# A stack of graph layers on one core: products of constants in TensorE's waits

## The chip, the core and the metric

The kernel runs on one core of a Trainium2 chip. A core has five engines with an instruction stream each: TensorE (matrix products and transposes), VectorE, ScalarE, GpSimd and SyncE. They meet only through semaphores. TensorE writes its products into PSUM, which has 8 banks of 512 fp32 columns in each of 128 partitions; VectorE and ScalarE read the banks and write to SBUF. The metric is the device time of one execution in microseconds. Before the change three runs took 831.81, 829.25 and 830.32 us: a median of 830.32 us.

## The reference

Four residual blocks work on x (2048 nodes, 128 channels) and one weighted adjacency matrix (2048 x 2048). The third is a graph U-Net, in which most of the waits lie:

```python
h = jnp.maximum(_layernorm(x), 0.0);  x = x + _L0_gnn_ref(h, adj)   # (adj.T @ h) / column sums
h = jnp.maximum(_layernorm(x), 0.0);  x = x + _L1_gnn_ref(h, adj, W, b)
h = jnp.maximum(_layernorm(x), 0.0);  x = x + _L2_gnn_ref(h, adj, ...)   # the U-Net below
h = jnp.maximum(_layernorm(x), 0.0);  x = x + _L3_gnn_ref(h, adj, weight)

x = _bn(relu(_gcn(x, adj, conv_w[0], conv_b[0])))
for i in range(1, 4):                        # down: 2048 -> 1024 -> 512 -> 256 nodes
    A2 = _augment(A)                         # (A + I) @ (A + I), zero diagonal
    score = tanh(x @ p / norm(p)); vals, perm = top_k(score, n // 2)
    x = x[perm] * vals[:, None];  A = A2[perm][:, perm]
    x = _bn(relu(_gcn(x, A, conv_w[i], conv_b[i])))
for i in range(3):                           # up: 256 -> 512 -> 1024 -> 2048 nodes
    x = res + zeros.at[perm].set(x)
    x = _bn(relu(_gcn(x, Aj, ...)))          # no relu in the last
```

`_gcn` multiplies the adjacency matrix, normed by node degrees, with x @ W; `_bn` norms every channel over all nodes.

## The kernel before

Each engine has its own program, written out by hand in the order in which it runs; nothing schedules it. The function for TensorE is the last one (L1279). Semaphores count: an instruction that depends on another engine waits until a count is reached. TensorE takes its instructions strictly in the order of the program, so that an instruction that waits holds up all behind it.

The class `Banks` (L39) plans who has which PSUM bank. Each stage is given a bank in the order of the program: the banks 0 to 3 for the sums of the large products, and 4 to 7 in turn for the rest. `wait_free(pe, stage, i)` makes TensorE wait until the user of that bank before this stage has read it; `filled` tells the reader that the bank is full, and `read` that it is free again.

The stages which the change touches are these. In all of them TensorE waits for another engine or for a transfer.

- **A pooling** (`pooling(l)`, L1528, levels 0, 1 and 2 with 2048, 1024 and 512 nodes) follows a graph convolution and its batch norm. TensorE waits for the batch norm (VectorE gathers moments, ScalarE applies them, L771) and multiplies the pooling vector with all nodes: the scores (L1535), in fp32, 512 nodes at a time. VectorE clamps them (L1121), and TensorE turns them into a column (L1540). Then comes the ranking. For each of the 16, 8 or 4 tiles of 128 nodes VectorE compares the tile's scores with those of the tiles behind it (L1137 to L1143, semaphore `cmp`), ScalarE sums the comparisons along a row (L784), and TensorE sums them along a column, by products with a column of ones (L1547, the bank of `rank`). With the ranks VectorE writes one-hot rows (L1162), from which TensorE computes the list of kept nodes (L1563, the bank of `perm`). In level 1 TensorE also transposes blocks of the matrix (`natural`) behind each of the first four tiles.
- **A gather** takes the kept rows of the matrix from HBM with indirect transfers that GpSimd issues (L569). In level 0 there are eight such row tiles of 1 MB; three buffers hold them, and the fourth is issued when TensorE has transposed the first (L599). VectorE adds the unit matrix to a tile that landed (L1176), TensorE transposes it into the four banks 4 to 7 (`sel_l0(rt)`, L1579), ScalarE and VectorE read them out as an fp16 pair (L829, L1183), and the product with the kept columns follows (L1606). In levels 1 and 2 `gathered` (L1649) transposes row tiles as they land, in fp32, and the product is L1669.
- **A step up** (L1674) transposes the output of a batch norm (`to_natural`, tiles `upnat`), which ScalarE and VectorE split into two fp16 parts (L868, L1253), places it by one-hot products (L1688) and goes into the next convolution (L1469, L1516). After the last one, `to_natural("unet_nat", ...)` (L1702) waits for the batch norm of 2048 nodes.

Two constants exist from the start: `ones16`, 128 x 128 fp16 ones, and `ident16`, the fp16 unit matrix.

Of the kernel before, what the change touches and what calls it, by code (L numbers as in the profile page):

```python
# [99 lines left out]
def graph_stack_kernel(nc, x, adj, sage_w, sage_b, conv_w, conv_b, pool_w, bn_g, bn_b, cat_w, out):  # L100
    ctx = ExitStack()
    with ctx:
# [5 lines left out]
        def sem(name):  # L108
            if name not in sems:
                sems[name] = ctx.enter_context(nc.semaphore(name))  # L110
            return sems[name]
# [1167 lines left out]
        def _(pe):  # L1279
            T = nc.tensor  # L1280

            def transposes(stage, q, src, n):
# [3 lines left out]
                    ins = T.transpose(aux(stage, q)[:, i * P:(i + 1) * P], src(i), ident[:, :])  # L1286
                bk.filled(ins, stage, q)

            pe.wait_ge(sem("consts"), 4)
            pe.wait_ge(sem("ones"), 3)  # L1290

# [236 lines left out]
            def pooling(l):  # L1528
                srow, cmp = scratch(l)[0:2]
                w = CW[l]  # L1530
                pe.wait_ge(*at("pool_b", l, 1))
                for q in range(QL[l]):
                    pe.wait_ge(*at("bn", l, q + 1))
# [8 lines left out]

                bk.wait_free(pe, f"rank{l}")
                for t in range(TL[l]):
                    pe.wait_ge(*at("cmp", l, cmps(l, t)))
                    for u in range(t, TL[l]):
                        ins = T.matmul(aux(f"rank{l}")[:, u:u + 1], cmp[t % 4][:, u * P:(u + 1) * P], ones_bf[:, :],  # L1547
                                       start=(t == 0 and u == 0), stop=(t == TL[l] - 1 and u == TL[l] - 1),
                                       skip_group_check=True)
                    if t < TL[l] - 1:  # L1550
                        ins.then_inc(sem("cmp_used"), 1)
                    else:
                        bk.filled(ins, f"rank{l}")
                    for rt, q in nat_in_pooling(l, t):
                        natural(l, rt, q)
# [62 lines left out]
                    step(15, stop=True)  # L1618

            for rt in range(4):  # L1620
                sel_l0(rt)
            sel_b0(0)
            for rt in range(4):
# [18 lines left out]
            for l in (1, 2, 3):  # L1642
# [11 lines left out]
                                   len(chunk_tiles(l, q)))  # L1654

                for rt in range(TL[l + 1]):
                    gathered("L", gst, rt)
                gathered("B", bst, 0)
                for rt in range(TL[l + 1]):
# [12 lines left out]
                features_transposed(l)  # L1672

            for g, l in ((3, 2), (4, 1), (5, 0)):  # L1674
                to_natural(f"upnat{l}", lambda q: pe.wait_ge(*at("bn", g, q + 1)), bn_out(g), l + 1)

                pe.wait_ge(*at("up_hi", l, QL[l + 1]))
# [21 lines left out]
                          (lambda: pe.wait_ge(sem("at_lo_back"), 64), both[2:])])  # L1699
                else:  # L1700
                    conv(g + 1, lambda q: bk.wait_read(pe, f"upin{l}", q))
            to_natural("unet_nat", lambda q: pe.wait_ge(*at("bn", 6, q + 1)), zT0, 0)  # L1702
            product("prod3", x_ready(3), None, [(lambda: None, both)], hooks={
                (0, c): [lambda c=c: h_transposed_chunk(3, 2 * c - 2), lambda c=c: h_transposed_chunk(3, 2 * c - 1)]
# [26 lines left out]
```

## Time and profile before

| | before |
|---|---|
| three runs, median | 830.32 us (829.25 to 831.81) |
| profiled execution, span from first to last instruction | 834.1 us |
| mean granted TensorE clock in it | 0.893 |
| TensorE busy, products | 707.6 us (85%) |
| VectorE, ScalarE, GpSimd busy | 305.6, 239.1, 138.0 us |

No other time of the profiled execution is recorded than its span; it is 3.8 us above the median of the runs, and durations read from it are used as they are. A timeline row gives the start in us from the first instruction, the time that the merged instructions took, the engine (PE is TensorE's products, DVE is VectorE, ACT is ScalarE), the line, the operation, output <- inputs, their count, and in square brackets the idle time before it with what ended it. An fp32 product over 512 columns shows as two instructions. A granted clock of 1.00 is 2.4 GHz, and 0.50 is 1.2 GHz.

### The profile page before, as it was taken

Reading aid. Unit: us, or ns where it says so; the run is one execution under the profiler, and the core shown is the slowest. Engines: PE = TensorE matmul, PEld = TensorE weight load, DVE = VectorE, ACT = ScalarE, POOL = GpSimd, SP = SyncE. Lnnn points to the kernel's source line nnn. Section 1 sums busy time; section 2 is a strip of 40 time slices with the busy share of each in tenths; the row PEclk is TensorE's granted clock in tenths of the full one; section 3 lists DMA queues with packets and bytes.
Section 4 is the critical chain, followed back from the end, with each engine's and each line's share of the span. In section 5 each row is a group of like instructions: output and inputs, shape, how many; then the busy total and the mean of one; then the engine's idle time right before and its main releaser. Section 6 shows DMA issues by size and latency. Waiting matters only on the chain.

```text
span 834.1 us, 10940 instructions
## 1 busy us (share of the span) xinstructions
PE 707.6 (85%) x3724; PEld 398.0 (48%) x3724; DVE 305.6 (37%) x753; ACT 239.1 (29%) x454; POOL 138.0 (17%) x117
## 2 busy tenths in 40 slices
PE   3899999989735599999999987689746697897898
PEld 2555654645324564454454455464424343443455
DVE  5777673242485970100111012511133234214601
ACT  5566632221174542110011023420332111101401
POOL 5699600000002351100110000140020000000000
PEclk9999999999855899999999989569857697999799
DMA  7455199000003933111220003269326000200001
GB/s 283 150 202 204 51 389 408 10 1 1 1 2 143 345 96 121 47 57 50 76 75 25 26 26 151 79 211 350 148 76 264 39 0 1 101 1 6 1 1 51
DMA packets 28997, 89.00 MB, mean 107 GB/s; under 512 B 1960, under 2 KB 11072, under 8 KB 25888
## 3 DMA queue, kind: packets, MB, share of 16 engines
q1 hardware_dynamic: 23584, 65.55, 20.9%
q0 software_dynamic: 5376, 22.94, 8.2%
q8 instruction: 25, 0.41, 0.2%
q14 instruction: 12, 0.10, 0.0%
HBM read 58.34 MB, written 30.15 MB: 106 GB/s over the span
## 4 chain that ended last, share of the span: by engine, by line
PE 73%; DVE 12%; ACT 7%; DMA 4%; issue 3%; POOL 0%; DVEq 0%; ACTq 0%; POOLq 0%
PE ps L1606 19%; PE ps L1365 18%; PE ps L1322 6%; PE ps L1516 5%; PE ps L1286 4%; PE ps L1669 4%; PE ps L1318 3%; PE ps L1688 3%; ACT mid L784 2%; PE ps L1469 2%; DMA big<-in_adj,perm 2%; PE ps L1591 2%; PE ps L1351 2%; PE ps L1535 1%; ACT mid L664 1%
## 5 line engine op out<-in xcount | busy, mean ns | idle before, releaser
L1365 PE MATMUL ps<-big,mid 128*128 128x512 f16 (+1 forms) x768 | 175.0, 386 | 7.6 <-DVE mid L932 2.7
L1606 PE MATMUL ps<-big 128*128 (+1 forms) x768 | 169.8, 379 | 4.1 <-ACT big L648 2.6
L1365 PEld LDWEIGHTS ps<-big,mid 128*128 128x128 f16 (+1 forms) x768 | 75.5, 99 | 99.9 <-issue 21.1
L1606 PEld LDWEIGHTS ps<-big 128*128 (+1 forms) x768 | 74.6, 98 | 94.9 <-issue 11.3
L648 ACT ACTIVATE mid<-ps 128x512 f32<-128x512 f32 (+2 forms) x53 | 29.9, 590 | 257.1 <-PE ps L1606 146.6
L1286 PE MATMUL ps<-ident,big 128*128 128x128 f32 x220 | 40.5, 350 | 34.5 <-ACT big L771 11.8
L1286 PEld LDWEIGHTS ps<-ident,big 128*128 128x128 f32 x220 | 34.1, 182 | 43.4 <-ACT big L771 14.2
L1516 PE MATMUL ps<-mid,big 128*128 128x512 f32 (+1 forms) x84 | 45.6, 649 | 10.0 <-ACT big L750 8.7
L1322 PE MATMUL ps<-mid 128*128 128x512 f32 x96 | 51.6, 620 | 0.0
L1192 DVE COPY big<-ps 128x1024 f16<-128x1024 f16 x12 | 7.8, 687 | 118.5 <-PE ps L1591 118.4
L952 DVE SCALAR_TENSOR_TENSOR big<-ps,big 128x512 f16<-128x512 f32 x64 | 41.7, 685 | 25.3 <-ACT big L684 25.3
L564 POOL TENSOR_TENSOR mid<-mid 128x2048 f32<-128x2048 f32 x11 | 49.8, 4524 | 0.0
L648 ACT ACTIVATE big<-ps 128x512 f32<-128x512 f32 (+3 forms) x54 | 39.2, 751 | 29.7 <-PE ps L1286 25.7
L684 ACT ACTIVATE big<-ps 128x512 f16<-128x512 f32 x64 | 37.0, 596 | 31.1 <-PE ps L1318 31.0
L1318 PEld LDWEIGHTS ps<-ident,mid 128*128 128x128 f32 x196 | 25.6, 147 | 38.6 <-issue 38.6
L1318 PE MATMUL ps<-ident,mid 128*128 128x128 f32 x196 | 31.6, 284 | 13.0 <-POOL mid L560 10.5
L1286 PE MATMUL ps<-ident,mid 128*128 128x128 f32 x188 | 33.2, 322 | 5.8 <-ACT mid L771 5.8
L1286 PEld LDWEIGHTS ps<-ident,mid 128*128 128x128 f32 x188 | 27.5, 168 | 18.3 <-issue 10.9
L583 POOL TENSOR_SCALAR_AFFINE_SELECT mid<-mid 128x128 f32<-128x128 f32 x14 | 4.1, 294 | 186.5 <-ACT mid L648 186.5
L1669 PE MATMUL ps<-big 128*128 128x512 f32 (+1 forms) x80 | 33.8, 581 | 0.0
L1516 PEld LDWEIGHTS ps<-mid,big 128*128 128x128 f32 x84 | 15.8, 213 | 20.0 <-issue 19.8
L829 ACT ACTIVATE big<-ps 128x512 f16<-128x512 f32 x32 | 17.4, 600 | 23.8 <-PE ps L1286 23.8
(201 smaller groups left out, 822.9 us busy)
## 6 DMA issues: line engine op xcount, KB each, us to landing
adjT_part<-big SPq DMA_DIRECT2D x8, 2048.0 KB, 21.8
big<-adjT_part SPq DMA_DIRECT2D x8, 2048.0 KB, 12.7
mid<-in_adj SPq DMA_DIRECT2D x12, 1024.0 KB, 4.9
res<-in_adj SPq DMA_DIRECT2D x4, 1024.0 KB, 4.8
a1T_rows<-mid SPq DMA_DIRECT2D x8, 512.0 KB
a_rows<-big SPq DMA_DIRECT2D x8, 512.0 KB, 2.6
x_nat<-in_x SPq DMA_DIRECT2D x4, 256.0 KB, 3.7
features<-mid SPq DMA_DIRECT2D x1, 1024.0 KB
```

The costliest lines, as they stand in the source:

```text
L564: nc.gpsimd.tensor_tensor(colacc, colacc, a, ALU.add).then_inc(sem("colacc"), 1)
L648: bk.read(nc.scalar.activation(dst, src, ACT.Copy, **kw), stage, i)
L684: nc.scalar.activation(at_hi[:, 4 * q:4 * q + 4, it * P:(it + 1) * P], aux("adjT", 4 * it + q).rearrange("p (a b) -> p a b", a=4), ACT.Cop ...
L952: bk.read(V.scalar_tensor_tensor(dst[1], aux("adjT", u).rearrange("p (a b) -> p a b", a=4), S, dst[0], ALU.mult, ALU.subtract), "adjT", u)
L1286: ins = T.transpose(aux(stage, q)[:, i * P:(i + 1) * P], src(i), ident[:, :])
L1318: ins = T.transpose(aux("adjT", u)[:, i * P:(i + 1) * P], src, ident[:, :])
L1322: ins = T.matmul(ps[:, q, :], h_nat[:, it, :], a[:, q * 512:(q + 1) * 512], start=(it == 0), stop=(it == 15), skip_group_check=True)
L1365: ins = T.matmul(ps[:, q, :], xx[:, k, :], atp[j][:, k, q * 512:(q + 1) * 512], start=start and n == 0, stop=stop and n == len(pairs) - 1, ...
L1516: ins = T.matmul(ps[:, q, 0:w], ys[:, k, :], aT[l][:, k, q * w:(q + 1) * w], start=(k == 0), stop=last, skip_group_check=True)
L1606: ins = T.matmul(ps[:, bk.bank(f"sel0_{c}_{half}"), :], sel_b[c % 3][jb][:, k, :], sel_l[jl][:, k, half * 512:(half + 1) * 512], start=sta ...
L1669: ins = T.matmul(ps[:, c % 4, 0:NL[l + 1]], csel[:, k, c * P:(c + 1) * P], rsel[:, k, :], start=(k == 0), stop=(k == TL[l] - 1))
L1688: ins = T.matmul(ps[:, q, 0:CW[l]], up_parts[j][:, r, :], up_hot[l][r % 2][:, q * CW[l]:(q + 1) * CW[l]], start=(r == 0 and j == 0), stop= ...
```

## The change

A helper `idle_product(stage, i, n)` waits until the bank of the stage named is free, and then issues n products of `ones16` with `ident16`, repeated four times to 512 columns, into that bank. Nobody reads them: the stage itself starts its bank anew. It is called at these places in TensorE's program, always ahead of the instruction that waits:

- `score`: 16 products in level 0, 12 in level 1, 12 in level 2, ahead of the wait for the batch norm
- `perm`: 3 products ahead of each tile of a ranking that has no `natural` behind it: 16 tiles in level 0, 4 in level 1, 4 in level 2
- `selL0`: 24 products ahead of the first gathered row tile of level 0, and 8 ahead of each of the next three
- `selL1` and `selL2`: 16 ahead of the first, and 3 ahead of each of the others (3 in level 1, 1 in level 2)
- `upnat`: 12 in each of the three steps up; `unet_nat`: 12

That makes 252 products with 128 x 512 outputs. Nothing is taken away, and no other engine's program changes.

```diff
+            def idle_product(stage, i, n):
+
+                bk.wait_free(pe, stage, i)
+                for _ in range(n):
+                    T.matmul(ps[:, bk.bank(stage, i), :], ones16[:, :],
+                             ident16[:, :].unsqueeze(1).to_broadcast([P, 4, P]), start=True, stop=True)
...
             def pooling(l):
                 srow, cmp = scratch(l)[0:2]
                 w = CW[l]
+                idle_product(f"score{l}", 0, 16 if l == 0 else 12)
                 pe.wait_ge(*at("pool_b", l, 1))
...
                 for t in range(TL[l]):
+                    if not nat_in_pooling(l, t):
+                        idle_product(f"perm{l}", 0, 3)
                     pe.wait_ge(*at("cmp", l, cmps(l, t)))
...
             for rt in range(4):
+                idle_product(f"selL0_{rt}", 0, 24 if rt == 0 else 8)
                 sel_l0(rt)
...
                 for rt in range(TL[l + 1]):
+                    idle_product(f"selL{l}_{rt}", 0, 16 if rt == 0 else 3)
                     gathered("L", gst, rt)
...
             for g, l in ((3, 2), (4, 1), (5, 0)):
+                idle_product(f"upnat{l}", 0, 12)
                 to_natural(f"upnat{l}", lambda q: pe.wait_ge(*at("bn", g, q + 1)), bn_out(g), l + 1)
...
+            idle_product("unet_nat", 0, 12)
             to_natural("unet_nat", lambda q: pe.wait_ge(*at("bn", 6, q + 1)), zT0, 0)
```

TensorE's program at the ranking of level 0, before the change (an x and a number at the end is a count of like instructions; `cmp` counts VectorE's comparisons, `bank5` is the bank of `perm`):

```order
L1540 MATMUL ps<-ident,mid 128x1 [waits bank3_free] x4
L1547 MATMUL ps<-ones_bf,mid 128x1 [waits cmp,bank3_free]
L1547 MATMUL ps<-ones_bf,mid 128x1 x15
L1547 MATMUL ps<-ones_bf,mid 128x1 [waits cmp]
L1547 MATMUL ps<-ones_bf,mid 128x1 x14
L1547 MATMUL ps<-ones_bf,mid 128x1 [waits cmp]
```

And with the change, whose lines are 7 to 10 higher there (L1557 is L1547, L1293 the new product):

```order
L1548 MATMUL ps<-ident,mid 128x1 [waits bank2_free] x4
L1548 MATMUL ps<-ident,mid 128x1 [waits bank3_free] x4
L1293 MATMUL ps<-ident16,ones16 128x512 [waits bank5_free,bank3_free]
L1293 MATMUL ps<-ident16,ones16 128x512 x2
L1557 MATMUL ps<-ones_bf,mid 128x1 [waits cmp]
L1557 MATMUL ps<-ones_bf,mid 128x1 x15
L1293 MATMUL ps<-ident16,ones16 128x512 [waits bank5_free]
L1293 MATMUL ps<-ident16,ones16 128x512 x2
L1557 MATMUL ps<-ones_bf,mid 128x1 [waits cmp]
L1557 MATMUL ps<-ones_bf,mid 128x1 x14
L1293 MATMUL ps<-ident16,ones16 128x512 [waits bank5_free]
```

Three products stand between the column sums of a tile and the wait for the next tile's comparisons, so that they come ahead of that wait and ahead of all behind it.

TensorE's program at the second gathered row tile of level 0 before the change (`g_unit` counts VectorE's additions of the unit matrix):

```order
L1286 MATMUL ps<-ident,big 128x128 [waits bank5_free]
L1286 MATMUL ps<-ident,big 128x128 x3
L1286 MATMUL ps<-ident,big 128x128 [waits bank6_free,g_unit]
L1286 MATMUL ps<-ident,big 128x128 x3
L1286 MATMUL ps<-ident,big 128x128 [waits bank7_free]
L1286 MATMUL ps<-ident,big 128x128 x3
```

And with the change:

```order
L1286 MATMUL ps<-ident,big 128x128 [waits bank5_free]
L1286 MATMUL ps<-ident,big 128x128 x3
L1293 MATMUL ps<-ident16,ones16 128x512 [waits bank6_free]
L1293 MATMUL ps<-ident16,ones16 128x512 x7
L1286 MATMUL ps<-ident,big 128x128 [waits bank6_free,g_unit]
L1286 MATMUL ps<-ident,big 128x128 x3
L1286 MATMUL ps<-ident,big 128x128 [waits bank7_free]
```

The first of the eight products waits for bank 6, for which the first transpose of this tile waited before.

## Rows read from the trace of the kernel before

**Rows 1.** The page: granted clock in 40 slices; chain that ended last, by engine.

```profile
PEclk9999999999855899999999989569857697999799
...
PE 73%; DVE 12%; ACT 7%; DMA 4%; issue 3%; POOL 0%; DVEq 0%; ACTq 0%; POOLq 0%
```

**Rows 2.** Windows: stretch, length, busy time (instructions) of PE, PEld, DVE, ACT, POOL, clock, DMA.

```profile
232.00:253.00 21.00, 6.33 (x139) 4.96 (x137) 19.13 (x48) 17.08 (x30) 0.00 (x0) 0.53 0.01 2
...
278.00:280.00 2.00, 2.00 (x15) 1.53 (x16) 1.61 (x3) 1.36 (x3) 0.96 (x2) 1.00 0.99 416
...
538.00:556.00 18.00, 11.96 (x53) 10.36 (x52) 1.38 (x2) 6.96 (x16) 6.60 (x8) 0.50 0.73 233
...
643.00:653.00 10.00, 7.66 (x17) 3.58 (x18) 2.51 (x10) 1.86 (x6) 0.00 (x0) 0.50 0.55 222
...
692.00:700.70 8.70, 7.22 (x21) 3.53 (x22) 3.40 (x5) 2.64 (x4) 0.00 (x0) 0.50 0.00 1
```

**Rows 3.** The chain in order of time: start, us, what.

```profile
512.16 0.86 PE ps L1516 x2
...
736.02 10.36 PE ps L1365 x48
```

**Rows 4.** TensorE's waits: engine, line, releaser: us in total, times, longest us.

```profile
PE ps L1547 <- DVE mid L1143: 14.1, 16, 2.6
PE ps L1286 <- ACT big L771: 11.8, 3, 4.2
PE ps L1286 <- DMA big<-a_rows,perm: 9.8, 6, 3.0
...
PE ps L1547 <- DVE big L1143: 5.5, 7, 1.7
```

**Rows 5.** Timeline of the pooling of level 0.

```profile
224.86 6.10 PE L1535 MATMUL ps<-res,mid 128*128 128x512 f32 x8 [4.42 <-DVE mid L1117]
...
236.25 0.56 PE L1547 MATMUL ps<-ones_bf,mid 128*128 128x1 bf16 x15 [0.93 <-DVE mid L1143]
...
253.19 0.17 DVE L1148 TENSOR_TENSOR passed<-later,passed 128x15 f32<-128x15 f32 x1 [0.96 <-ACT mid L784]
```

**Rows 6.** Timeline of the gather of level 0, TensorE.

```profile
269.45 3.67 PE L1286 MATMUL ps<-ident,big 128*128 128x128 f32 x16 [5.45 <-DVE big L1176]
273.31 2.36 PE L1286 MATMUL ps<-ident,big 128*128 128x128 f32 x16 [0.19 <-DVE big L1183]
277.96 2.36 PE L1286 MATMUL ps<-ident,big 128*128 128x128 f32 x16 [2.29 <-DVE big L1183]
284.12 3.43 PE L1286 MATMUL ps<-ident,big 128*128 128x128 f32 x16 [3.80 <-DVE big L1183]
```

**Rows 7.** Timeline of the pooling and the gather of level 1.

```profile
520.79 3.75 PE L1535 MATMUL ps<-mid 128*128 128x512 f32 x4 [4.28 <-DVE mid L1117]
...
531.98 0.38 PE L1547 MATMUL ps<-ones_bf,big 128*128 128x1 bf16 x7
...
534.84 0.17 DVE L1148 TENSOR_TENSOR passed<-later,passed 128x7 f32<-128x7 f32 x1 [1.25 <-ACT big L784]
...
542.64 1.97 PE L1286 MATMUL ps<-ident,big 128*128 128x128 f32 x8 [3.05 <-DMA big<-a_rows,perm]
...
551.54 5.38 PE L1286 MATMUL ps<-ident,big 128*128 128x128 f32 x24 [1.43 <-DMA big<-a_rows,perm]
```

**Rows 8.** Timeline of the pooling and the product of level 2.

```profile
607.04 2.05 PE L1535 MATMUL ps<-mid 128*128 128x512 f32 x2 [4.17 <-ACT mid L771]
...
625.62 5.43 PE L1669 MATMUL ps<-big 128*128 128x256 f32 x16
```

**Rows 9.** Timeline of the steps up, and of the wait after the last.

```profile
662.17 5.83 PE L1688 MATMUL ps<-big 128*128 128x512 f16 x16 [0.69 <-ACT big L868]
...
695.45 16.61 PE L1688 MATMUL ps<-mid,big 128*128 128x512 f16 x64 [0.69 <-ACT big L868]
...
771.29 3.67 PE L1286 MATMUL ps<-ident,mid 128*128 128x128 f32 x16 [5.85 <-ACT mid L771]
```

## The prediction

> **What bounds the kernel now.** I read the page first. Its row of the granted clock is at 9 (1.00, 2.4 GHz) in the slices where TensorE works through, and at 5 to 8 in slices 11 to 14 and in nine from the 24th to the 38th, which are the poolings, gathers, steps up and the last wait; the chain that ended last is TensorE for 73% [rows 1]. So the end is set by TensorE, and in 13 of 40 slices by a TensorE at a lowered clock.
>
> The windows show what that clock goes with. In the ranking of level 0 TensorE is busy 6.33 of 21 us, and the clock is 0.53. In the gather of level 1 it is 0.50, and in the last step up, 692 to 700.7 us, 0.50 with TensorE busy 7.22 of 8.7 us: the engine had waited 4.2 us just before, and the work behind the wait runs at 1.2 GHz until the clock rises again [rows 2, 4]. This is what the change can win: not the waits, but the slow work behind them.
>
> The two speeds come from the chain. At the full clock 48 fp16 products over 512 columns took 10.36 us, 0.216 us each, and one fp32 product (two instructions) 0.86 us [rows 3]. At 0.50 the last fp32 scores took 3.75 us for two products, which is twice that [rows 7]. A product of constants thus costs 0.216 us, or 0.43 at half clock.
>
> **The change, part by part.** Nothing is removed; 252 products are added, 54 us at the full clock and 108 at half. TensorE runs in order, so every one that isn't finished when its wait ends delays what stands behind it. Four places of work are gained from, and three paid for.
>
> (a) Scores. In level 0 the 16 products (3.5 us) start behind the convolution, in a wait of 4.42 us, in a bank that was read long ago; 0.9 us are left idle. The four scores took 6.10 us [rows 5]; at 0.86 each they take 3.44: -2.6 us. VectorE clamps each score behind it, and its column is next in the chain, so the gain passes on. Level 1: 12 products (2.6 us) in 4.28 us, and 3.75 us become about 1.9: -1.9 [rows 7]. Level 2: 2.6 us in 4.17, and 2.05 become about 1.0: -1.0 [rows 8]. Sum -5.5; if the clock doesn't hold over the rest of the wait, 0.
>
> (b) Rankings. Nothing is won here: the column sums are products over a single column, bound by their weight loads, VectorE and ScalarE set the pace, and VectorE waits for ScalarE at the end, 0.96 us in level 0 [rows 5]. So the products can only cost. In level 0 TensorE waits 16 times, 14.1 us in all, 2.6 of them the first time [rows 4]. Three products take 0.65 us at the full clock: 15 times 0.65 is 9.7 us in the other 11.5, which fits but for the last few short waits. At half clock they take 1.28, 15 times 19.2 us: 7.7 over, less about 0.7 of slack, +7.0. What is queued behind are the sums of the next tile, and behind them VectorE, which may be four tiles ahead, no more. The stretch was at 0.53. I expect that the clock falls ahead of the first tile, where three products stand in a gap of more than 3 us between the scores and the first comparisons, and is back some tiles later, since TensorE is busy nearly without a break once three products at half clock outlast the wait; from then on it catches up. I take +1.0, near the full-speed end. In level 1 the four tiles with products have waits of some 1 us in all, since TensorE runs on from the fifth tile's sums [rows 7]; 12 products are 2.6 us or 5.1, and the slack there is VectorE's 1.25 us at ScalarE: +0.3 to +2.8, I take +1.3. In level 2 they stand against the rest of the 5.5 us of the small rankings' waits [rows 4]: +0.2 to +2.5, +1.2. Sum +3.5, between +0.5 and +12.3.
>
> (c) Gather of level 0. The 24 products (5.2 us) fit the 5.45 us ahead of the first tile, or nearly, and its transposes take less than 3.67 us. That wins nothing: what it releases is the fourth transfer, and the transfers stand in a queue that is busy all the time (DMA share 0.99) [rows 2, 6]. The eight products ahead of each of the next three tiles are exposed. They wait for the same bank as the tile's first transpose, and that bank, not the tile, ended the waits: VectorE's reads did, after 0.19, 2.29 and 3.80 us [rows 6]. So each adds 1.7 us, 3.4 at half clock. For the second and third tile it is given back, as TensorE has time before VectorE comes to them and the transfers are late anyway. For the fourth, whose 16 transposes (3.43 us) are followed by the first product of the level, the full clock would save about what the products cost; at half clock it is a loss of 1.8 to 3.4 us. I take +1.1, between 0 and +5.
>
> (d) Gathers of levels 1 and 2. In level 1, 16 products (3.5 us, 6.9 at half clock) stand against a wait of 3.05 us [rows 7], and start at half clock, since the ranking's end leaves it there (0.50 from 538 us on [rows 2]). They end late by 0.4 to 3.8 us, I think by 1.5, and the eight transposes behind them are faster by 1: even. The fourth tile comes by transfer at the same time as before, and the 24 transposes behind it, 5.38 us, go to half, 2.7, plus 0.5 us for the reads of the banks that then set the pace: -2.2; the product begins at full clock, -0.3. With +0.1 for the first tile, -2.4; between +3.8 and -3.3. In level 2 the lateness goes into the next waits for transfers (six in the two levels, 9.8 us [rows 4]). The product of 5.43 us [rows 8] goes to 16 times 0.216, 3.5: -2.0, and the transposes ahead -0.3. Sum of (d) -4.7.
>
> A page speaks against this term. The Trainium skill's TensorE: Matmul & The Clock Gate, Part 4: PE-mode transpose, says that the full clock doesn't engage for transposes, which don't count as busy in the same way. By it the 2.2 and 0.3 us on transposes would be nothing, and the sum below 2.5 us smaller, 818.6 us. The trace disagrees: 16 transposes took 3.43 us at 284 us, and 2.36 us at 278 us under a granted clock of 1.00, though reads of the banks paced them [rows 2, 6].
>
> (e) Steps up. The three waits are 11.8 us together [rows 4]; 12 products are 2.6 us and fit into each, at half clock 5.1 and don't (0.9 to 1.8 us over). First step: 643 to 653 us ran at 0.50 with TensorE busy 7.66 us [rows 2]; half of that is 3.8, and I take -2.8, as the second fp16 part is written by VectorE meanwhile and the clock may fall again in the waits inside the stretch. Second: 16 products of 5.83 us [rows 9] go to 3.5, -2.4, and what the transposes ahead win, 0.5, VectorE's second part takes back. Third: 7.22 us busy at 0.50 [rows 2], half is 3.6; the 64 products alone go from 16.61 us [rows 9] to 64 times 0.216, 13.8. I take -3.4. Sum -8.6, between +3.6 and -9.8.
>
> (f) The last wait is 5.85 us [rows 9]. Twelve products fill 2.6 us at its beginning; 3.2 us stay idle at its end, and the clock is likely down again when the transposes begin. 0, at best -2.5.
>
> Sum: -5.5 + 3.5 + 1.1 - 4.7 - 8.6 = -14.2 us. From the profiled span of 834.1 that is 819.9. The runs' median lies 3.8 us under that span, so I carry the difference over: 830.3 - 14.2 = 816.1.
>
> **Rivals.**
> B: the products pay the half clock in all three rankings. (b) is then +12.3 instead of +3.5: 8.8 more, 825. For it speaks the 0.53 before; against it, that TensorE would then be busy nearly through, and such stretches in this trace are at 1.00.
> C: the waits cover all. (b) +0.5, (c) 0 and step one -3.8: 5.1 less, 811. For it: 10 of 14 us in the ranking. Against it: (c)'s bank.
> D, slower: products of constants don't hold the clock. Then nothing is won, all 252 cost 0.43 us, and what outlasts its wait is added: rankings 12.3; first gather 24 times 0.43, 10.2 us against 5.45, +4.8, and the fourth tile +3.4; level 1 +3.8, level 2 +2; steps up 3 times 5.1 against 11.8, +3.6. That is +30, 860. It decides from the point on where the clock stays at 0.50 in the steps up as well as in the rankings. Against it: transposes, products with a constant too, were followed by 1.00.
> E: the clock is held, but falls again in the short waits behind the products, so that half of (a), (d) and (e) is left, -9.4, against +4.6 and a little more of (b): within 2.5 us of no change, 828.
>
> **How the numbers follow.** The forecast as worked out (813 to 821) has 0.55, B 0.19, C 0.15, E 0.05, D 0.06. The range from 809 to 826 takes in the forecast, B and C with the uncertainty of their terms. About 0.3%, 2.5 us, is what can be told from no change. Faster by more: the forecast, C and nearly all of B with a little of E, 0.89; same 0.05; slower 0.06.
>
> **What would show it.** (a): the scores of level 0 in about 3.5 us right behind the products. (b): three products in the ranking at 0.65 or at 1.3 us, and whether VectorE's L1148 still waits for ScalarE last. (c): TensorE at the fourth gathered tile later than 284.1 + 3.4 us, measured from the ranking's end, or not. (d): 24 transposes in about 3.2 us. (e): the 64 products in 13.8 us. The forecast is wrong if the clock stays at 0.5 in these stretches although TensorE is kept busy, or if TensorE and not ScalarE ends the rankings by more than 3 us.

## The result, and the profile after

The change took 819.54 us (814.68 to 821.23) against 831.07 us (829.25 to 832.63) for the kernel before, run beside it: a ratio of 0.985, with an interval of 0.9826 to 0.9874. That is 3.4 us above the predicted 816.1 and inside the range of 809 to 826. Timed again beside the experiments it took 818.25 against 830.96 us, 0.9859 (0.9833 to 0.9885). Its profiled execution took 819.21 us, with a span of 817.4 and a mean granted clock of 0.96, where it was 0.893.

The page of the changed kernel: the granted clock in 40 slices, the chain that ended last by engine, and the group of the new products.

```profile
PEclk9999999999997999999999999999898999999799
...
PE 76%; DVE 11%; ACT 6%; DMA 3%; issue 3%; POOL 0%; DVEq 0%; ACTq 0%; POOLq 0%
...
L1293 PE MATMUL ps<-ident,ones 128*128 128x512 f16 x252 | 65.7, 402 | 5.0 <-DVE big L1183 4.2
```

In [rows 1] thirteen slices were below 9; now four are. TensorE has 65.7 us more to do (a mean of 402 ns, since products overlap in the records) and the kernel ends earlier. By the two pages all its products together are busy for 737.8 us, 30.2 more than before, so the old ones take some 35 us less (an estimate, as records overlap).

TensorE's waits in the changed kernel (line, releaser, us in total, times, longest).

```profile
PE ps L1293 <- DVE big L1183: 4.2, 3, 1.7
...
PE ps L1286 <- ACT big L771: 3.3, 2, 1.6
...
PE ps L1557 <- DVE mid L1143: 2.5, 5, 1.8
```

Against [rows 4] the ranking's 14.1 us of waits are 2.5, and the 11.8 at the batch norms ahead of the steps up are 3.3. The first row is the price seen in the code: the products of the gather of level 0 wait for a bank themselves.

Windows of the changed kernel, with the columns of [rows 2]: the ranking of level 0; the list of kept nodes behind it; the gather of level 0; that of level 1; the beginning of the last step up; the first product behind that.

```profile
227.50:248.50 21.00, 17.57 (x187) 7.33 (x185) 19.14 (x48) 17.08 (x30) 0.00 (x0) 0.92 0.00 2
251.00:261.00 10.00, 9.71 (x124) 7.58 (x123) 4.80 (x14) 3.95 (x16) 3.52 (x4) 0.50 0.26 86
261.50:284.50 23.00, 18.59 (x133) 12.49 (x132) 19.18 (x21) 9.43 (x18) 7.62 (x7) 1.00 0.97 368
533.00:551.00 18.00, 14.63 (x87) 9.04 (x86) 2.64 (x5) 6.51 (x16) 8.63 (x10) 1.00 0.74 244
...
675.50:684.20 8.70, 6.31 (x32) 2.96 (x31) 5.12 (x12) 3.01 (x5) 0.00 (x0) 1.00 0.00 1
698.20:701.40 3.20, 3.20 (x9) 1.06 (x7) 0.00 (x0) 0.00 (x0) 0.00 (x0) 0.50 0.79 323
```

The ranking went from a granted clock of 0.53 to 0.92, the gather of level 1 and the last step up from 0.50 (called half clock below) to 1.00 (full clock). VectorE and ScalarE did the same work in the ranking as before (19.13 and 17.08 us then).

The timeline of the changed kernel, in the order of the stages. L1543 are the scores, L1557 the column sums, L1293 the new products, L1286 transposes, L1616 and L1681 the large products of the gathers, L1372 the products over all 2048 nodes, L1701 the one-hot products.

```profile
222.78 3.67 PE L1543 MATMUL ps<-res,mid 128*128 128x512 f32 x8 [0.97 <-DVE mid L1117]
...
230.59 1.44 PE L1293 MATMUL ps<-ident,ones 128*128 128x512 f16 x3
...
233.92 0.81 PE L1293 MATMUL ps<-ident,ones 128*128 128x512 f16 x3
...
255.86 3.65 PE L1286 MATMUL ps<-ident,res 128*128 128x128 f32 x16
259.31 6.29 PE L1293 MATMUL ps<-ident,ones 128*128 128x512 f16 x24
265.43 1.91 PE L1286 MATMUL ps<-ident,big 128*128 128x128 f32 x16
269.03 1.90 PE L1293 MATMUL ps<-ident,ones 128*128 128x512 f16 x8 [1.69 <-DVE big L1183]
...
287.35 4.17 PE L1616 MATMUL ps<-big 128*128 128x512 f16 x12 [2.34 <-ACT big L648]
...
517.74 1.95 PE L1543 MATMUL ps<-mid 128*128 128x512 f32 x4 [1.70 <-DVE mid L1117]
...
530.16 0.17 DVE L1152 TENSOR_TENSOR rank<-ps,passed 128x8 f32<-128x8 f32 x1 [0.63 <-PE ps L1557]
...
533.63 3.62 PE L1293 MATMUL ps<-ident,ones 128*128 128x512 f16 x16
537.82 1.10 PE L1286 MATMUL ps<-ident,big 128*128 128x128 f32 x8 [0.58 <-DMA big<-a_rows,perm]
...
598.21 1.10 PE L1543 MATMUL ps<-mid 128*128 128x512 f32 x2 [0.64 <-DVE mid L1117]
...
605.72 0.16 DVE L1152 TENSOR_TENSOR rank<-ps,passed 128x4 f32<-128x4 f32 x1 [1.67 <-PE ps L1557]
...
607.38 3.62 PE L1293 MATMUL ps<-ident,ones 128*128 128x512 f16 x16
...
615.88 3.62 PE L1681 MATMUL ps<-big 128*128 128x256 f32 x16
...
627.76 3.79 PE L1293 MATMUL ps<-ident,ones 128*128 128x512 f16 x12
...
649.01 3.92 PE L1701 MATMUL ps<-big 128*128 128x512 f16 x16 [0.69 <-ACT big L868]
...
679.78 13.99 PE L1701 MATMUL ps<-mid,big 128*128 128x512 f16 x64 [0.69 <-ACT big L868]
...
697.63 5.30 PE L1372 MATMUL ps<-big,mid 128*128 128x512 f16 x16 [2.57 <-DVE mid L1065]
...
754.69 3.38 PE L1286 MATMUL ps<-ident,mid 128*128 128x128 f32 x16 [3.29 <-ACT mid L771]
...
760.64 23.70 PE L1372 MATMUL ps<-big,mid 128*128 128x512 f16 x96 [2.57 <-DVE mid L932]
```

Read it against [rows 5 to 9]. The scores went from 6.10, 3.75 and 2.05 us to 3.67, 1.95 and 1.10, the product of level 2 from 5.43 to 3.62, the 64 one-hot products from 16.61 to 13.99. In the ranking of level 0 three products take 1.44 us ahead of the second and third tiles, and 0.81 from the fourth on; in the change's second profile it is 1.44 ahead of the third to the fifth, and 0.81 from the seventh on. One row runs against the change: the first 16 products behind the last step up take 5.30 us. The kernel before had the same wait ahead of them (the second row here; the others are the start of the product of level 0 and the product behind the last wait):

```profile
292.23 3.03 PE L1606 MATMUL ps<-big 128*128 128x512 f16 x12 [2.64 <-ACT big L648]
...
715.92 3.61 PE L1365 MATMUL ps<-big,mid 128*128 128x512 f16 x16 [2.57 <-DVE mid L1065]
...
777.70 23.34 PE L1365 MATMUL ps<-big,mid 128*128 128x512 f16 x96 [2.73 <-DVE mid L932]
```

**By stages.** Each number is the distance in us between the starts of two TensorE instructions, in one profiled execution each; the new products don't count as a start. Scores: from the first score to the first column sum. Ranking: from there to the list of kept nodes. Gathers 0 and 1: from there to the level's first product; the product of level 0 from there to the next convolution, and gather 2 with its product likewise. A step up: from the first product of the convolution ahead of it to that of the convolution behind it. The last row: from there to the transposes behind the last wait. "One column" and "no ranking" are experiments told below.

| stage | before | one column | change | change again | no ranking | predicted against before |
|---|---|---|---|---|---|---|
| scores 0, 1, 2 together | 21.57 | 20.32 | 15.88 | 15.86 | 16.04 | -5.5 |
| ranking 0 | 19.52 | 19.60 | 19.61 | 19.61 | 19.52 | +1.0 |
| ranking 1 | 8.17 | 8.17 | 8.28 | 7.95 | 7.73 | +1.3 |
| ranking 2 | 2.99 | 3.08 | 4.48 | 3.13 | 2.99 | +1.2 |
| gather 0 | 37.96 | 37.69 | 37.58 | 37.97 | 38.68 | +1.1 |
| product of level 0 | 190.76 | 190.74 | 192.16 | 190.73 | 192.10 | 0 |
| gather 1 | 20.95 | 19.01 | 17.99 | 19.24 | 20.71 | -2.4 |
| gather 2 and product | 16.90 | 16.81 | 13.90 | 13.83 | 14.53 | -2.3 |
| step up 1 | 14.01 | 13.81 | 13.07 | 11.96 | 12.53 | -2.8 |
| step up 2 | 22.59 | 23.06 | 20.02 | 19.96 | 20.24 | -2.4 |
| step up 3 | 43.99 | 44.08 | 40.76 | 40.76 | 42.16 | -3.4 |
| last convolution's product | 55.37 | 55.37 | 57.06 | 57.06 | 57.06 | 0 |

### The profile page after: what moved, and what is told of

Read it like the earlier page. It is cut to its first block, busy times and chain, and to the rows that moved or that the text cites. A ratio compares the mean times of both kernels' runs of the same rounds, so it can differ in the third digit from the quotient of the medians.

```text
span 817.4 us, 11444 instructions
## 1 busy us (share of the span) xinstructions
PE 737.8 (90%) x3976; PEld 400.5 (49%) x3976; DVE 304.9 (37%) x753; ACT 237.5 (29%) x454; POOL 137.8 (17%) x117
## 4 chain that ended last, share of the span: by engine, by line
PE 76%; DVE 11%; ACT 6%; DMA 3%; issue 3%; POOL 0%; DVEq 0%; ACTq 0%; POOLq 0%
PE ps L1616 21%; PE ps L1372 18%; PE ps L1329 6%; PE ps L1523 5%; PE ps L1286 4%; PE ps L1681 4%; PE ps L1325 3%; PE ps L1293 3%; PE ps L1701 2%; PE ps L1476 2%; PE ps L1358 2%; PE ps L1601 1%; ACT mid L664 1%; PE ps L1573 1%; DMA big<-in_adj,perm 1%
## 5 line engine op out<-in xcount | busy, mean ns | idle before, releaser
L1372 PE MATMUL ps<-big,mid 128*128 128x512 f16 (+1 forms) x768 | 176.6, 388 | 9.0 <-DVE mid L932 2.6
L1616 PE MATMUL ps<-big 128*128 (+1 forms) x768 | 171.0, 381 | 3.8 <-ACT big L648 2.9
L1372 PEld LDWEIGHTS ps<-big,mid 128*128 128x128 f16 (+1 forms) x768 | 76.1, 100 | 102.2 <-issue 23.7
L1616 PEld LDWEIGHTS ps<-big 128*128 (+1 forms) x768 | 74.9, 98 | 95.0 <-issue 11.5
L1293 PE MATMUL ps<-ident,ones 128*128 128x512 f16 x252 | 65.7, 402 | 5.0 <-DVE big L1183 4.2
L684 ACT ACTIVATE big<-ps 128x512 f16<-128x512 f32 x64 | 36.9, 596 | 29.6 <-PE ps L1325 29.5
L1325 PEld LDWEIGHTS ps<-ident,mid 128*128 128x128 f32 x196 | 25.1, 145 | 37.8 <-issue 37.8
L1325 PE MATMUL ps<-ident,mid 128*128 128x128 f32 x196 | 31.0, 279 | 12.7 <-POOL mid L560 10.6
L1293 PEld LDWEIGHTS ps<-ident,ones 128*128 128x128 f16 x252 | 23.6, 101 | 30.9 <-issue 6.0
L1286 PE MATMUL ps<-ident,big 128*128 128x128 f32 x220 | 29.1, 277 | 8.5 <-DMA big<-a_rows,perm 3.4
L1286 PEld LDWEIGHTS ps<-ident,big 128*128 128x128 f32 x220 | 24.9, 142 | 16.7 <-DMA big<-a_rows,perm 6.2
L1286 PE MATMUL ps<-ident,mid 128*128 128x128 f32 x188 | 29.2, 290 | 3.4 <-ACT mid L771 3.3
L1286 PEld LDWEIGHTS ps<-ident,mid 128*128 128x128 f32 x188 | 23.8, 150 | 16.1 <-issue 10.6
L1681 PE MATMUL ps<-big 128*128 128x512 f32 (+1 forms) x80 | 31.6, 550 | 0.0
## 6 DMA issues: line engine op xcount, KB each, us to landing
big<-adjT_part SPq DMA_DIRECT2D x8, 2048.0 KB, 12.7
```

Source lines behind the costliest of these rows:

```text
L684: nc.scalar.activation(at_hi[:, 4 * q:4 * q + 4, it * P:(it + 1) * P], aux("adjT", 4 * it + q).rearrange("p (a b) -> p a b", a=4), ACT.Cop ...
L1293: T.matmul(ps[:, bk.bank(stage, i), :], ones16[:, :], ident16[:, :].unsqueeze(1).to_broadcast([P, 4, P]), start=True, stop=True)
L1325: ins = T.transpose(aux("adjT", u)[:, i * P:(i + 1) * P], src, ident[:, :])
L1372: ins = T.matmul(ps[:, q, :], xx[:, k, :], atp[j][:, k, q * 512:(q + 1) * 512], start=start and n == 0, stop=stop and n == len(pairs) - 1, ...
L1616: ins = T.matmul(ps[:, bk.bank(f"sel0_{c}_{half}"), :], sel_b[c % 3][jb][:, k, :], sel_l[jl][:, k, half * 512:(half + 1) * 512], start=sta ...
L1681: ins = T.matmul(ps[:, c % 4, 0:NL[l + 1]], csel[:, k, c * P:(c + 1) * P], rsel[:, k, :], start=(k == 0), stop=(k == TL[l] - 1))
```

## The experiments

**What is it about the products: that they stand there, or what they do?** All 252 stay, over one column instead of 512.

```diff
-  T.matmul(ps[:, bk.bank(stage, i), :], ones16[:, :], ident16[...4 times...])
+  T.matmul(ps[:, bk.bank(stage, i), 0:1], ones16[:, :], ident16[:, 0:1], ...)
```

> All 252 products of constants stay where they are, with the same two instructions each and the same waits for banks, but they compute one column in place of 512. Theory (the columns keep the clock up, and that is the whole gain): the granted clock falls in the same stretches as in the kernel before (mean near 0.89), and the time is that of before within 0.3%, 831 us. Rival (TensorE is kept from idling, or its instruction stream runs ahead, whatever it computes): a time near that of the change, 820 us, with a clock near 0.96.

830.99 against 830.28 us: 1.0002 (0.9988 to 1.0016), with a mean clock of 0.895. Its timeline at the first scores:

```profile
218.73 0.54 PE L1293 MATMUL ps<-ident,ones 128*128 128x1 f16 x16
223.31 5.96 PE L1543 MATMUL ps<-res,mid 128*128 128x512 f32 x8 [4.04 <-DVE mid L1117]
```

The sixteen are over in 0.54 us, and the scores behind them take 5.96. So neither the instructions themselves nor their waits for the banks move the time; the work that TensorE does in the wait is what holds the clock. The kernel serves as a second sample of the kernel before, too: from the first score (223.31) to the end of its span (828.8) are 605.5 us, where before's profile has 609.2 (834.1 - 224.86).

**Which half earns what.** The helper returns at once for the stages left out: the first kernel keeps the 48 products of the steps up and the last wait, the second all others.

```diff
+  if not stage.startswith("up") and stage != "unet_nat":   # first
+      return
+  if stage.startswith("up") or stage == "unet_nat":        # second
+      return
```

> Only the 48 products ahead of the three steps up and of the last transposes are left (36 and 12). Theory, the prediction's terms (e) and (f): -8.6 + 0 us against before, in the profile of the change -1.8, -2.4 and -3.2 at the three steps, so 822 to 824 us. Rival (the steps up win because the clock was already up from the poolings and gathers ahead of them): under -4 us.

> The change without the 48 products of the steps up and of the last transposes: scores, rankings and gathers alone. Theory, the prediction's terms (a) to (d): -5.6 us against before, by the profiles -7, so 823 to 826 us; with the run of the steps up alone it adds up to the whole change. Rival (the half-clock products in the rankings and at the gathers eat up what scores and gathers win): within 2 us of before.

The first took 822.8 us, 0.991 (0.9888 to 0.9933), or -7.5 us; the second 826.96, 0.9942 (0.9914 to 0.997), or -4.8 by that ratio and -3.3 by the medians (one of its eight executions took 819.34). Together they make -12.3 or -10.8, and the change itself is at -11.5 and -12.7: within their intervals the halves add up. The first is near what the prediction had for it (-8.6), the second somewhat less (-5.6).

**Do the rankings' products only cost?** The change without these 72:

```diff
+  if stage.startswith("perm"):
+      return
```

> The change without the 72 products in the three rankings. Theory, the prediction's term (b): they only cost, 3.5 us by the prediction and 1.7 by the profile of the change, so this is faster than the change by 1 to 4 us, 816 to 819 us. Rival (they are what keeps the clock up for the transposes and the products of constants of the gathers behind them): slower than the change by 1 to 3 us, and the gathers begin at half clock.

824.58 us, 0.9922 (0.9905 to 0.9938): 5 to 6 us slower than the change, against 0.985 and 0.9859. Taking them out should have won 3.5. The trace of this kernel behind the rankings of level 1 and of level 2, where L1295 is the new product:

```profile
537.50 5.33 PE L1295 MATMUL ps<-ident,ones 128*128 128x512 f16 x16
...
611.70 1.09 PE L1286 MATMUL ps<-ident,mid 128*128 128x128 f32 x4
612.58 5.34 PE L1295 MATMUL ps<-ident,ones 128*128 128x512 f16 x16
```

In level 2 the gather's 16 products take 5.34 us where the change's took 3.62 in both of its profiles (607.38 above is the first). In level 1 it is less plain: 5.33 us here, 3.62 in the change's first profile, but 5.27 in its second:

```profile
530.78 5.27 PE L1293 MATMUL ps<-ident,ones 128*128 128x512 f16 x16
```

By the table the three gathers are 4.45 us longer than in the first and 2.9 longer than in the second, and the rankings, without their products, 2.1 and 0.45 shorter. Together that is 2.3 to 2.4 us lost; the rest lies in the third step up (1.4), far behind the rankings, and in places whose length differs between the change's own two profiles. So the direction is shown, and less than half of its size.

Then each of the two alone, added to the kernel before: the 72 products of the rankings, and the 92 of the gathers.

```diff
+  if not stage.startswith("perm"):    # first; second: "selL"
+      return
```

> Only the 72 products behind the first rows of a ranking are added to the kernel before; all else is as it was. Theory 1, as the prediction's step (b) had it: they can only cost, up to 3.5 us over the three rankings, so this kernel is at 830 to 833 us, ratio 1.000 to 1.004. Theory 2, from the change without its ranking products, which was slower than the change: with them the clock is up when the transposes and the row sums behind a ranking begin, and what they cost themselves (0.1 to 1.5 us a ranking) is given back there: 827 to 830 us, ratio 0.996 to 1.000, with the first-gather, level-1 and level-2 stages together 1 to 3 us shorter than in the kernel before.

> Only the 92 products in the waits of the three gathers are added to the kernel before. Theory 1, as the prediction's steps (c) and (d) had it: +1.1 us in gather 0, -2.4 and -2.3 us in the two smaller gathers, so 827 us, ratio 0.996, without help from the ranking products. Theory 2: without the ranking products TensorE comes to the gathers at half clock, the products there run at half clock too and outlast their waits, so the gathers win less than half of that: 829 to 831 us, ratio 0.998 to 1.001.

Rankings alone: 830.9 against 831.67 us, 0.9997 (0.9985 to 1.0008). Gathers alone: 830.7, 0.9987 (0.997 to 1.0005). Neither is told from no change. The two together with the scores bring 4.8 us, but by the stages of that kernel's profile its scores, 15.86 us in all, win 4.5 against the one-column kernel, as much as the whole. The scores' products alone weren't run, so it isn't shown that rankings and gathers earn anything there. In the profile of the rankings' products alone the three rankings are 2.4 us longer than the one-column kernel's and the three gathers 1.7 shorter: what the products cost is mostly given back behind them. Its trace shows why no more comes of it (L1286 behind the list of kept nodes, and at the first gathered tile of level 1):

```profile
536.41 1.07 PE L1286 MATMUL ps<-ident,mid 128*128 128x128 f32 x8
541.23 1.97 PE L1286 MATMUL ps<-ident,big 128*128 128x128 f32 x8 [3.74 <-DMA big<-a_rows,perm]
```

Eight transposes behind the ranking take 1.07 us, the eight behind the transfer's wait 1.97: the clock that the ranking kept is lost in the next empty wait. And in the kernel with the gathers' products alone:

```profile
539.33 5.61 PE L1295 MATMUL ps<-ident,ones 128*128 128x512 f16 x16
```

Where the change's first profile has 3.62, sixteen products take 5.61: they begin at half clock and outlast the transfer. This kernel won 2.4 us in the stage of gather 2 (14.41 against 16.81 to 16.90) and nothing in gather 1 (19.51, the one-column kernel 19.01), and other stages were longer than in before's profile by up to 1.0 us (the large product of level 0, 191.77 against 190.76), though nothing of the change stands in them; the first 12 instructions of that product took 4.10 us, and 3.03 in before's. The prediction took the terms as independent, (b) as a cost and (c) and (d) together as a gain of 3.6. The runs don't bear that out: the rankings' products alone cost less than 1 us by the interval, and are worth 5 to 6 us where the others stand too.

**Is the change repeatable, and does the bank of gather 0 cost?** With the change timed again, the eight products ahead of the gathered tiles 2 to 4 went to a bank that is idle there.

```diff
-  idle_product(f"selL0_{rt}", 0, 24 if rt == 0 else 8)
+  idle_product("sel0_0_0" if rt else "selL0_0", 0, 8 if rt else 24)
```

> The change itself, unaltered, on the same chip and beside the same runs of the kernel before as the three variants that follow. Every theory expects the ratio found so far, 0.985, so 818 us where before is 830 us. Its profile is a second sample of where the clock falls.

> The eight products ahead of the second to fourth gathered tile of level 0 go into bank 0, which nobody reads then, and no longer into the bank for which the tile's own transposes wait. Theory, the prediction's term (c): in the tile's bank the products start only when the wait is over, and delay the fourth tile; in bank 0 they run within the wait, the transposes of the fourth tile start 1.7 us earlier and the first product of the level 1 to 1.5 us earlier: 1 us faster than the change. Rival (VectorE's reads of the banks set the pace of these tiles either way): the first product of the level at the same distance from the ranking's end as in the change, no difference.

The other bank: 821.07 us, 0.987 (0.985 to 0.989), beside the change's 0.9859. Its timeline:

```profile
273.31 1.89 PE L1293 MATMUL ps<-ident,ones 128*128 128x512 f16 x8
275.80 2.36 PE L1286 MATMUL ps<-ident,big 128*128 128x128 f32 x16 [0.59 <-DVE big L1183]
277.99 1.89 PE L1293 MATMUL ps<-ident,ones 128*128 128x512 f16 x8
281.04 2.36 PE L1286 MATMUL ps<-ident,big 128*128 128x128 f32 x16 [1.16 <-DVE big L1183]
```

Now the transposes wait for the bank, not the products, and from the first gathered tile's transposes to the fp16 transposes behind the fourth are 15.61 us, 17.26 and 17.29 in the change. The exposure of (c) was real, 1.7 us at this place, and gather 0 as a whole is 36.26 us, 37.58 and 37.97 in the change. In the time it doesn't show: in this profile the level's product (192.11 against 190.73 us in the change's second profile) and the ranking of level 1 (9.58 against 7.95) were longer. The change's first profile has the long product as well (192.16); whether the ranking's length follows from the edit wasn't settled.

**The first tile of a ranking.** Products stand ahead of the first comparisons, in the long wait, and fewer ahead of the others.

```diff
-  if not nat_in_pooling(l, t):
-      idle_product(f"perm{l}", 0, 3)
+  if t == 0:
+      idle_product(f"rank{l}", 0, (10, 7, 6)[l])
+  elif not nat_in_pooling(l, t):
+      idle_product(f"perm{l}", 0, (3, 2, 1)[l])
```

> In the rankings 10, 7 and 6 products (levels 0, 1, 2) in the wait ahead of the first tile's comparisons, in place of 3, 0 and 3; ahead of the other tiles 3, 2 and 1 in place of 3. Theory: the half-clock stretches in the rankings of the change (3.4 us each at 230, 524 and 602 us) come from that first wait; filled, the rankings stay at full clock, and the 1.5 us that the ranking of level 2 lost and the 0.8 us by which TensorE was last in level 1 go: 1.5 to 2.5 us faster than the change. Rival (fewer products ahead of the later tiles of levels 1 and 2 leave the clock to fall ahead of the gathers, as without any): 1 to 3 us slower than the change.

820.31 us, 0.9861 (0.9837 to 0.9884): no difference from the change, where one theory had it 1.5 to 2.5 us faster and the other 1 to 3 slower. Its trace behind the first scores, and at the gather of level 1:

```profile
225.83 2.33 PE L1293 MATMUL ps<-ident,ones 128*128 128x512 f16 x10
...
230.00 0.53 PE L1559 MATMUL ps<-ones_bf,mid 128*128 128x1 bf16 x15 [0.37 <-DVE mid L1143]
...
530.23 5.24 PE L1293 MATMUL ps<-ident,ones 128*128 128x512 f16 x16
```

The half clock at the second and third tile is gone, and TensorE waits for each tile's comparisons from the first on. The rankings of levels 1 and 2 are at 7.71 and 3.08 us, 8.28 and 4.48 in the change's first profile (7.95 and 3.13 in the second). But the gather of level 1 begins its products at half clock, 5.24 us for 16, and its stage is 20.17 us, 17.99 and 19.24 in the change: what the ranking saves is not seen at the end. A late start need not cost anything, though: in level 2 its 16 products took 5.30 us as well, and gather 2 is 13.85 us, 13.90 in the change.

**More products in more places.** Counts fitted to each wait, the two edits above, and products in waits that the change leaves empty: ahead of the convolutions' products, behind the gather of level 0, and ahead of the last block's product.

```diff
+  idle_product(stage, 0, {"conv0": 5, "conv6": 10, "prod3": 11}.get(stage, 0))
...
+  idle_product(f"conv{g}", 0, {1: 7, 2: 9, 3: 8, 4: 5, 5: 5}[g])
...
+  idle_product(f"score{l}", 0, (19, 18, 14)[l])
...
+  idle_product("sel0_0_0" if rt else "selL0_0", 0, (24, 6, 8, 12)[rt])
...
+  idle_product("sel0_0_0", 0, 9)
...
+  idle_product(f"upnat{l}", 0, 14 if l == 2 else 18)
...
+  idle_product("unet_nat", 0, 25)
```

> Products of constants at more waits, sized by the profile of the change: the two variants above together (6, 8 and 12 products in bank 0 at the gathered tiles of level 0, 9 more ahead of the first product there); 19, 18 and 14 at the scores; 14 or 18 at the steps up; 25 at the last transposes; and, new, in the wait ahead of each convolution of levels 1 to 3 (7, 9, 8, 5, 5) and ahead of the first product of the first and last convolution and of the last layer (5, 10, 11). Theory (what is left is half-clock time in the work behind waits): the stretches at half clock in the change's profile, 6.8 us at 486, 6.8 at 582, 6.8 at 623, 3.4 at 637 and at 698, 10.2 at 756 us, go in part; half of about 20 of these 37 us is won, with 2 us from the variants: 806 to 812 us. Rival (the new products outlast their waits, since each begins behind products over one column that let the clock fall): no better than the change, 818 us or more.

806.77 us against 830.96, 0.9705 (0.9688 to 0.9723), the fastest kernel of this study; mean clock 0.981. The clock on its page, and its timeline behind the last step up (L1374 is L1372 there):

```profile
PEclk9999989999998999999999998999999999999999
```

```profile
685.46 2.32 PE L1293 MATMUL ps<-ident,ones 128*128 128x512 f16 x10 [0.84 <-DVE mid L1259]
687.61 3.62 PE L1374 MATMUL ps<-big,mid 128*128 128x512 f16 x16
```

Ten products in the wait of 2.57 us, and the 16 behind it are back from 5.30 to 3.62 us, at a price of 0.4 us: the first one comes 4.15 us behind the convolution's input product, 3.73 in the change.

Two kernels take it apart: without the products in the new places (but the one behind gather 0), and without those of the rankings.

```diff
+  if stage.startswith("conv") or stage == "prod3":               # first
+      return
+  if stage.startswith("perm") or stage.startswith("rank"):       # second
+      return
```

> The kernel with more products, without those that it has ahead of the convolutions and of the products that follow a gather or a last convolution (places in which the change has none). Theory 1: the new places give about half of its 12 us below the change, as TensorE otherwise begins those stages at half clock: 811 to 815 us. Theory 2: its gain is from the larger counts in the places that the change has already: 809 us or less.

> The kernel with more products, without those of the rankings. Theory 1, as in the change without its ranking products: they keep the clock for the gathers behind, and without them the kernel is 3 to 6 us slower than with them: 810 to 813 us. Theory 2: the larger counts in the gathers bring the clock back by themselves there: within 1.5 us of the kernel with more products, 805 to 808 us.

Without the new places: 815.76 us, 0.9821 (0.9782 to 0.986). Of the 12 to 13 us between the change and this version, these places hold 9.6 (0.0116 of 831, with an uncertainty of some 4). What the larger counts bring isn't told from nothing, since this interval and those of the change overlap. The 16 products behind the last step up take 5.30 us again:

```profile
695.51 5.30 PE L1376 MATMUL ps<-big,mid 128*128 128x512 f16 x16 [2.57 <-DVE mid L1065]
```

Without the rankings' products: 808.49 us, 0.9722 (0.9699 to 0.9744). That is nearer to the second theory: with more products in the other waits the rankings' are worth 1.4 us (0.0017 of 831), and the intervals overlap.

## Why the prediction was right, and where not

The mechanism was right, and rival D (constants don't hold the clock) fell: the products raise the granted clock, and the one-column control does not. By its steps:

- (a), scores, -5.5: right. The three stages are 5.7 us shorter than in before's profile. Against the one-column kernel, whose scores of level 2 took 3.84 us where before's took 4.87, it is 4.4.
- (b), rankings, +3.5: mis-sized, and wrong in "products can only cost". The three stages grew by 1.7 us in one profile and by 0.0 in the other. In level 0 it went as said: half clock at some of the first tiles, full from the fourth or the seventh, and VectorE unhurried. TensorE did end the small rankings in the first profile, by 0.63 us in level 1 and 1.67 in level 2 (VectorE's L1152 waits for L1557); in the second by nothing and 0.31, and before the change by nothing and 0.27. What failed was to cost a ranking by itself: taking its products out costs 5 to 6 us, of which rankings and gathers together show 2.3 to 2.4; where the rest comes from stays open.
- (c), gather 0, +1.1: the exposed products were right (1.7 us at the place), the stage as a whole came out at -0.4 and 0.0.
- (d), gathers 1 and 2, -4.7: in level 2 -3.0, more than the 2.3. In level 1 the stage is 3.0 and 1.7 us shorter than before's, but only 1.0 shorter and 0.2 longer than the one-column kernel's: before's profile had a long one here (20.95 against 19.01), and the term was worked out from it. Whether its products begin at half clock, as I expected, differed: 3.62 us for 16 in one profile, 5.27 in the other. On the transposes the row decided well: 16 fp32 transposes took 1.91 us in the window of gather 0 at 1.00, and 3.65 at 0.50 just ahead of it. The Trainium skill's TensorE: Matmul & The Clock Gate, Part 4: PE-mode transpose, has it that the full clock doesn't engage for them; these rows disagree.
- (e), steps up, -8.6: second and third right (-2.6 and -3.2). The first gave 0.9 and 2.0 in place of 2.8: its 12 products began at half clock in one profile, 3.79 us, a case that I had priced and not chosen. Missed altogether was what stands behind the third: the last convolution's first products lost 1.7 us at half clock in every kernel with products in the steps up and none ahead of this place. In the change's first profile the product of level 0 began so as well, its first 12 instructions 4.17 us against 3.03, and its stage is 1.4 us longer; in the second it isn't.
- (f), 0: right. The transposes and the wait behind them became 0.5 us shorter, the 96 instructions of the product behind 0.4 longer (23.70 us against 23.34).

Against rival B I had held that stretches in which TensorE is busy nearly through are at 1.00. The trace of before has some that aren't, such as the scores of level 0 and the list of kept nodes there (columns as in [rows 2]: busy 6.00 and 5.44 of 6 us at 0.60 and 0.50). So that argument was wrong, though B did not come:

```profile
225.00:231.00 6.00, 6.00 (x10) 2.31 (x10) 2.08 (x4) 1.87 (x3) 1.84 (x1) 0.60 0.01 3
...
254.00:260.00 6.00, 5.44 (x120) 4.37 (x120) 6.00 (x16) 0.67 (x2) 0.00 (x0) 0.50 0.01 3
```

The sum of -14.2 from before's profile was close to the trace (from first score to the end, 609.2 to 594.6 us, -14.6), and that is luck in part: (b), (c) and (d) came out some 4.5 us better than put, (e) 1.9 worse, and the two starts at half clock that were in no term took 3.1. The miss of 3.4 us at the end is in carrying the sum to the median. Before's profile was one of the longer executions: the one-column kernel, equal in time, needs 605.5 us for the stretch. Every other profiled execution here took 1.8 us more than its span, so that of before took about 835.9 (an estimate), above all recorded runs of that kernel; I had read its 3.8 us over the median as no more than a difference to carry along. Against the one-column kernel the change wins 10.9 and 13.6 us (591.9 in its second profile), as its runs do. Terms read from one profile carry its bad clocks with them.

## What to carry to other kernels

Where waits leave TensorE at half clock and the work behind them is what ends last, fill the waits with products of constants into a bank that the next reader starts anew, and fill neighbouring waits together: with the rankings' products alone an empty wait of 3.74 us took the clock back, and 16 products that began at half clock took up to 5.6 us in place of 3.62 and outlasted their wait. How much neighbours are worth to each other differs: the rankings' products brought 5 to 6 us in the change, and 1.4, within the noise, in the version with more. Size each by its wait at the full clock, and look behind the last filled wait for the next stage that begins at half clock. Work out gains from more than one profile where the clock is at stake, since where it falls differs from one execution to the next.

## What the runs showed of the hardware

- A busy TensorE isn't always at the full clock: from 251 to 261 us of the change it was busy 9.71 of 10 us, with one-column products, 16 transposes and the first products of constants, at a granted clock of 0.50.
- The same wait can keep or lose the clock: 2.57 us ahead of the last convolution's product, followed by 3.61 us for 16 products before and by 5.30 after. The instructions ahead of the wait are the same, but the 64 one-hot products among them took 16.61 and 13.99 us. The wait's length alone doesn't tell, and what does stays open.
- The change is less steady than the kernel before: 814.7 to 822.8 us over its ten runs, 828.8 to 834.3 over those of before. A higher clock alone doesn't make it so: the version with more products, at a mean of 0.981, stayed within 804.1 to 807.8 in five.
